# Recurrence: stacked high and low values, value matmuls of both halves together, stores from ScalarE's queue

## What was changed

The values are loaded once more from HBM, by four transfers a tile, so that the 32 rows of each bank stand twice in 64 partitions. ScalarE makes from them a rounded copy, negated in the second 32 rows (`scale=sign`), and a copy that is zero in the first 32 rows (`scale=is_low`); GpSimd adds the two, which gives the high part above the low part. One matmul of 64 rows then spreads both, where two of 32 rows did. The spreads of both halves of a unit stand one behind the other, ahead of the two context chunks. The bonus term is multiplied and added by VectorE, in place of ScalarE, GpSimd and eight matmuls with the identity. The stores of the context go from ScalarE's queue, and each of the three value chunks has a buffer of its own. The context of the last two sequences is projected in the first turn of channel mixing (that of the last one was there before), and the weights `w_fv` and `w_q` are loaded after all context stores. Several buffers have new places; that part of the diff is left out.

```diff
-            for ct in range(CT):
+            def load_values(T):
+
+                g, ct = divmod(T, CT)
+                sp.wait_ge(v_pads_set.sem, v_pads_set.per)
+                if T > 0:
+                    sp.wait_ge(v_lo_set.sem, T)
+                src = rec_mid[1, ct, :, g * GT:(g + 1) * GT - 1].rearrange("(h p r) n -> p r h n", h=HALF, p=2)
+                for p in range(2):
+                    for d in range(2):
+                        row = 64 * p + 32 * d
+                        sp.dma_start(v_dup[row:row + 32, :, 1:GT], src[p]).then_inc(v_in.sem, 16)
+
+            load_tile(0, 0)
+            load_values(0)
+            for ct in range(1, CT):
                 load_tile(0, ct)
             store_rec(GROUPS - 1)
 
...
             sp.wait_ge(rec_stored.sem, 80 * GROUPS)
             for m in range(2):
                 sp.dma_start(w_ctx[m][2], rows(w_kv[m])).then_inc(weights_in[5 + m].sem, 16)
-            for s in range(2):
-                load_ctx(s)
-            for n in range(4):
-                sp.dma_start(w_off_s[n][2], rows(w_off[n])).then_inc(weights_in[n].sem, 16)
+            load_ctx(0)
 
             for T in range(TILES):
+                if T + 1 < TILES:
+                    load_values(T + 1)
+                if T == 0:
+                    load_ctx(1)
+                if 4 <= T < 7:
+                    sp.dma_start(w_off_s[T - 4][2], rows(w_off[T - 4])).then_inc(weights_in[T - 4].sem, 16)
                 if 2 <= T < SEQS:
 
                     sp.wait_ge(ctx_full.sem, ctx_full.at(T - 2))
                     load_ctx(T)
                 if T > 0:
-                    for m in range(CT):
-                        store_ctx_keys(T - 1, m)
                     store_y(T - 1)
-                    for n in range(3):
-                        store_ctx_values(T - 1, n)
             store_y(TILES - 1)
...
             load_x3(0)
-            for m in range(CT):
-                store_ctx_keys(SEQS - 1, m)
             load_yg(1)
+            load_x3(1)
+
+            sp.wait_ge(ck_stored.sem, 16 * CT * SEQS)
             for n in range(3):
-                store_ctx_values(SEQS - 1, n)
+                sp.wait_ge(cv_stored[n].sem, 16 * SEQS)
+            sp.dma_start(w_off_s[3][2], rows(w_off[3])).then_inc(weights_in[3].sem, 16)
             sp.dma_start(w_off_s[4][2], rows(w_q)).then_inc(weights_in[4].sem, 16)
-            load_x3(1)
...
-                for i in (2 * h, 2 * h + 1):
-                    rows_i = slice(32 * i, 32 * i + 32)
-                    mm(bank[i][:, 0:GT], pick_r[rows_i, q, :], v_hi2[T % 2][rows_i, :], start=True, stop=False)
-                    last = mm(bank[i][:, 0:GT], pick_r[rows_i, q, :], v_lo2[T % 2][rows_i, :], start=False, stop=True)
+                for j in range(2):
+                    rows_j = slice(64 * j, 64 * j + 64)
+                    last = mm(bank[2 * h + j][:, 0:GT], pick_r[rows_j, q, :], v_pair[T % 2][rows_j, h, :], start=True, stop=True)
                 last.then_inc(vals_full.sem, 1)
...
                 for i in range(4):
-                    last = mm(bank[4][32 * i:32 * i + 32, 0:GT], window[:, col:col + 32], ring[X % RING][:, i, :], start=q == 0, stop=False)
-                if q == 3:
-                    pe.wait_ge(bonus_ready.sem, T + 1)
-                    for i in range(4):
-                        last = mm(bank[4][32 * i:32 * i + 32, 0:GT], ident[:, 32 * i:32 * i + 32], bonus, start=False, stop=True)
+                    last = mm(bank[4][32 * i:32 * i + 32, 0:GT], window[:, col:col + 32], ring[X % RING][:, i, :], start=q == 0, stop=q == 3)
                 last.then_inc(summed.sem, 1)
 
             def sum_bonus(T):
                 pe.wait_ge(rk_ready.sem, T + 1)
...
-                    pe.wait_ge(bonus_out.sem, T)
+                    pe.wait_ge(bonus_ready.sem, T)
                 mm(bank[5][:, 0:GT], f_ones[:, T % CT, :], rk, start=True, stop=True).then_inc(bonus_full.sem, 1)
...
                     for h in range(HALF):
                         spread_values(U, h)
-                        if U >= QUADS:
+                    for h in range(HALF):
+                        if QUADS <= U < ALL_UNITS - QUADS:
                             context(U // QUADS - 1, U % QUADS * HALF + h)
                 if U >= SUM_LAG:
...
                 if g is None:
-                    ctx_keys(SEQS - 1, 0)
+                    ctx_keys(SEQS - 2, 0)
...
+                    if g == 0:
+                        pe.wait_ge(off_lo.sem, off_lo.at(0, 4))
                     for ct in range(CT):
...
                 if g is None:
-                    ctx_keys(SEQS - 1, 2)
-                    ctx_keys(SEQS - 1, 3)
+                    ctx_keys(SEQS - 2, 3)
+                    ctx_values(SEQS - 2, 0, (0, 1, 2, 3))
...
-                    for i in (1, 2):
+                    for m in range(CT):
+                        ctx_keys(SEQS - 1, m)
+                    for i in range(3):
                         ctx_values(SEQS - 1, i, (0, 1, 2, 3))
                 if g is not None:
...
-            def keep_y(T):
-
-                act.wait_ge(summed.sem, QUADS * (T + 1))
-                if T >= 2:
-                    act.wait_ge(y_stored[T % 2].sem, 16 * (T // 2))
-                af(y_out[:, T % 2, :], bank[4][:, 0:GT], ACT.Copy).then_inc(y_ready.sem, 1)
-
-            def keep_bonus(T):
-
+            def high_v(T):
+
+                act.wait_ge(v_in.sem, 16 * 4 * (T + 1))
                 if T > 0:
-                    act.wait_ge(summed.sem, QUADS * T)
-                act.wait_ge(bonus_full.sem, T + 1)
-                af(bonus, bank[5][:, 0:GT], ACT.Copy).then_inc(bonus_out.sem, 1)
-
-            def high_v(T):
-
-                act.wait_ge(tile_in[T % CT].sem, 32 * (T // CT) + 32)
-                if T >= 2:
-                    act.wait_ge(vals_full.sem, vals_full.at(QUADS * (T - 1) - 1))
-                af(v_hi2[T % 2][:, 1:GT], rec_in[T % CT][:, 1, 0:GT - 1], ACT.Copy).then_inc(v_hi_set.sem, 1)
+                    act.wait_ge(v_lo_set.sem, T)
+                af(v_hi, v_dup, ACT.Copy, scale=sign).then_inc(v_hi_set.sem, 1)
+                af(v_low, v_dup, ACT.Copy, scale=is_low).then_inc(v_hi_set.sem, 1)
...
             def keep_ctx_values(s, n):
 
-                p, before = n % 2, s if n == 1 else 2 * s + n // 2
-                if before > 0:
-                    act.wait_ge(cv_stored[p].sem, 16 * before)
+                if s > 0:
+                    act.wait_ge(cv_stored[n].sem, 16 * s)
                 act.wait_ge(ctx_full.sem, ctx_full.at(s, CT + n + 1))
                 w = min(KT_W, CTXE - n * KT_W)
-                af(v_out[p][0:w, :], bank[6 + (s * CHUNKS + CT + n) % 2][0:w, :], ACT.Copy).then_inc(ctx_kept.sem, 1)
+                af(v_out[n][0:w, :], bank[6 + (s * CHUNKS + CT + n) % 2][0:w, :], ACT.Copy).then_inc(ctx_kept.sem, 1)
+
+            def store_ctx(s, i):
+
+                act.wait_ge(ctx_kept.sem, ctx_kept.at(s, i + 1))
+                if i < CT:
+                    act.dma_start(k_mid[s, :, i, :], k_out[i]).then_inc(ck_stored.sem, 16)
+                else:
+                    act.dma_start(v_mid[s, :, i - CT, :], v_out[i - CT][0:KT_W, :]).then_inc(cv_stored[i - CT].sem, 16)
...
             high_v(0)
-            for U in range(ALL_UNITS + SUM_LAG):
+            for U in range(ALL_UNITS):
                 T, q = divmod(U, QUADS)
                 if U < ALL_UNITS:
                     for h in range(HALF):
                         start_states(U, h)
+                    for h in range(HALF):
                         slot = q * HALF + h
-                        if T > 0 and slot < CT:
+                        if 0 < T < TILES - 1 and slot < CT:
                             keep_ctx_keys(T - 1, slot)
-                        if T > 0 and slot >= 5:
+                        if 0 < T < TILES - 1 and slot >= 5:
                             keep_ctx_values(T - 1, slot - 5)
+                        if 0 < T < TILES - 1 and slot not in (0, 5):
+                            store_ctx(T - 1, slot - 1 if slot < 5 else slot - 2)
+                        if 1 < T < TILES and slot == 0:
+                            store_ctx(T - 2, CHUNKS - 1)
                     if q == 0 and T + 1 < TILES:
                         high_v(T + 1)
                     if q == 1:
                         split_ctx(T)
-                if q == 2:
-                    if T > 0:
-                        keep_y(T - 1)
-                    if T < TILES:
-                        keep_bonus(T)
                 if U in (2, 3):
                     high_ctx_w(U - 2)
                 n, turn = divmod(U - (GROUPS - 1) * UNITS, 3)
-                if 0 <= n < 4 and turn == 2:
+                if 0 <= n < 3 and turn == 2:
 
                     await_weights(act, "off", n)
                     af(w_off_s[n][0], w_off_s[n][2], ACT.Copy).then_inc(off_hi.sem, 1)
...
+            def put_ctx_keys(s, m):
+                keep_ctx_keys(s, m)
```

(143 more changed lines are left out.)

## What the kernel has to compute

```python
def step(s, inp):                      # a scan over L = 100 tokens, 16 sequences
    k_l, v_l, w_l, r_l = inp
    a = k_l[..., :, None] * v_l[..., None, :]
    out = jnp.einsum('bhs,bhst->bht', r_l, faaaa * a + s)
    s_new = a + w_l[..., None] * s
    return (s_new, out)
...
x = x + y * g @ Wo.T                   # y: the outputs of the scan, normalised by head
...
h = jnp.concatenate([x, latents], axis=1)       # here x is the context, latents the result above
kv = (h @ kv_w + kv_b).reshape(b, p + k_len, NH, DH, 2)
kmat, v = (kv[..., 0], kv[..., 1])
```

## Baseline

| what | value |
|---|---|
| median of 3 runs | 1863.73 us (1857.46 to 1867.64) |
| the profiled execution, its own time | 1861.4 us |
| its span in the profile | 1859.6 us |
| TensorE matmul busy | 1680.1 us (90%) |
| TensorE weight loads busy | 1297.0 us (70%) |
| VectorE busy | 1050.0 us (56%) |
| ScalarE busy | 716.2 us (39%) |
| GpSimd busy | 519.3 us (28%) |
| mean DMA rate | 89 GB/s |

### One profiled run, no edit

The page is one execution under the profiler, slowest core; times in us unless marked ns, Lnnn a source line. Parts: engine busy times, 40 slices in busy tenths (PEclk is TensorE's granted clock), DMA queues, the critical chain, the costliest instruction groups (busy, mean ns, idle before and its releaser), DMA issues.

```text
span 1859.6 us, 26751 instructions
## 1 busy us (share of the span) xinstructions
PE 1680.1 (90%) x10608; PEld 1297.0 (70%) x10608; DVE 1050.0 (56%) x1788; ACT 716.2 (39%) x1487; POOL 519.3 (28%) x262
## 2 busy tenths in 40 slices
PE   4799999599999999989898877999998779999998
PEld 2678779366666666567787774666655558988998
DVE  3735624577788788756556535777777634322221
ACT  2343442322232233314424325777777623211211
POOL 0513404577877777600000011101000001111111
PEclk7698897699999999989998888999999879999999
DMA  4021222724334333321211214434333340201010
GB/s 161 18 89 38 70 87 75 255 88 138 109 115 140 116 116 107 106 84 52 89 53 36 99 57 127 114 102 118 113 93 92 130 170 1 71 1 71 0 36 18
DMA packets 115042, 165.27 MB, mean 89 GB/s; under 512 B 25072, under 2 KB 95344, under 8 KB 114928
## 3 DMA queue, kind: packets, MB, share of 16 engines
q1 hardware_dynamic: 113120, 162.07, 26.9%
q10 hardware_dynamic: 1808, 1.62, 0.3%
HBM read 106.78 MB, written 56.89 MB: 88 GB/s over the span
## 4 chain that ended last, share of the span: by engine, by line
PE 77%; DVE 9%; DMA 6%; issue 4%; ACT 2%; POOL 2%; SPq 0%; DVEq 0%; ACTq 0%; POOLq 0%
PE ps_all L728 18%; PE ps_all L730 16%; PE ps_all L729 16%; PE ps_all L1052 5%; DMA val_sb<-v_mid 4%; PE ps_all L1041 3%; PE ps_all L1125 3%; PE ps_all L828 2%; PE ps_all L816 2%; PE ps_all L1067 2%; DVE masked_s L1887 2%; PE ps_all L817 1%; PE ps_all L759 1%; DVE ring L1738 1%; DMA res_in<-x_mid 1%
## 5 line engine op out<-in xcount | busy, mean ns | idle before, releaser
L1606 POOL TENSOR_TENSOR ring<-ring,rec_in 128x1600 f32<-128x1600 f32 x64 | 232.6, 3634 | 106.2 <-DVE ring L1738 106.1
L1738 DVE TENSOR_TENSOR_SCAN ring<-rec_in,ps_all 128x400 f32<-128x400 f32 x256 | 238.7, 974 | 8.5
L1887 DVE CUSTOM_DVE_ANT_0 masked_s<-ps_all,mask_r 100x472 f32<-100x472 f32 x256 | 150.9, 646 | 98.0 <-PE ps_all L1041 98.0
L1729 DVE TENSOR_TENSOR ps_all<-rec_in,ps_all 128x792 f32<-128x792 f32 x128 | 124.5, 973 | 113.2 <-ACT ps_all L1273 113.1
L1456 ACT ACTIVATE probs<-masked_s,row_min 100x472 f32<-100x472 f32 x256 | 173.4, 679 | 36.1 <-DVE row_min L1887 35.9
L1641 POOL TENSOR_TENSOR hid_hi<-hid,one 128x400 fp32r<-128x400 f32 x64 | 54.7, 855 | 363.0 <-ACT hid L1525 363.0
L1951 DVE TENSOR_TENSOR hid_lo<-hid,hid_hi 128x400 fp32r<-128x400 f32 x64 | 36.8, 575 | 200.3 <-POOL hid_hi L1641 200.3
L1052 PE MATMUL ps_all<-heads_sb,probs 100*124 100x100 f32 x1024 | 124.4, 262 | 23.2 <-DVE pT L1892 23.0
L1525 ACT ACTIVATE hid<-ps_all,vec 128x400 f32<-128x400 f32 x64 | 38.1, 596 | 258.2 <-PE ps_all L730 258.2
L1052 PEld LDWEIGHTS ps_all<-heads_sb,probs 100*124 100x124 f32 x1024 | 98.8, 143 | 51.8 <-DVE pT L1892 43.5
L1555 POOL TENSOR_TENSOR mixed_raw<-mixed_raw,ext 128x1600 f32<-128x1600 f32 x16 | 68.0, 4280 | 210.1 <-DVE mixed_raw L1692 210.1
(11 more groups left out here) (286 smaller groups left out, 4220.2 us busy)
## 6 DMA issues: line engine op xcount, KB each, us to landing
rec_mid<-rec_out SPq DMA_DIRECT2D x16, 800.0 KB, 3.6
rec_in<-rec_mid SPq DMA_DIRECT2D x16, 800.0 KB, 4.5
v_mid<-v_out SPq DMA_DIRECT2D x48, 248.0 KB
val_sb<-v_mid SPq DMA_DIRECT2D x16, 744.0 KB
k_mid<-k_out SPq DMA_DIRECT2D x64, 182.0 KB, 3.4
key_sb<-k_mid SPq DMA_DIRECT2D x16, 728.0 KB
ctx_raw<-ctxT SPq DMA_DIRECT2D x16, 722.0 KB, 8.2
w_raw<-w_mlp SPq DMA_DIRECT2D x8, 1024.0 KB, 10.2
```

The lines of the kernel that those rows point to most:

```text
L1606: tt(ring[U % RING], ring[U % RING], spread(rec_in[T % CT][:, 2, :], 1, 4), ALU.mult).then_inc(weighed.sem, 1)
L1729: v.tensor_tensor(vals, spread(by_seq(rec_in[ct][:, 0, :])[:, :, 0:LEN - 1], 1, 2), vals, ALU.mult).then_inc(outer_ready.sem, 1)
L1738: last = v.tensor_tensor_scan(ring[U % RING][:, i, :], w, bank[i][:, 0:GT], 0.0, ALU.mult, ALU.add)
L1887: v.tensor_tensor_reduce(masked_s[a][0:LEN, :], bank[a][0:LEN, 0:KEYS], mask_r[s % 2][0:LEN, :], 1.0, MASKED, ALU.add, ALU.min, accum_out= ...
```

## Timing with the edit

Slower: a run takes 1.5% more time than it did.

The changed kernel took 1891.28 us as the median of 4 runs (1880.29 to 1898.41), the kernel before 1860.6 us on the same chip (4 runs, 1856.49 to 1867.64): a ratio of 1.015, 95% interval 1.0116 to 1.0184, so 1.5% slower. Run again later, beside the kernel before on one chip, the same kernel took 1881.09 us (6 runs) against 1866.35 us (10 runs): 1.0081, interval 1.0049 to 1.0113. The profiled execution has a span of 1896.6 us and is the slowest of its four.

A forecast was written before the change was run, and what follows sets the result against it. It took TensorE as the limit before (27.2 us a tile), VectorE with ScalarE's delay as that after (25.7 us). Its terms, -21 - 3 - 7 + 8 + 8 = -15 us, gave 1849 us, range 1832 to 1867.

The forecast's parts named there:

- shorter tiles of the recurrence: Recurrence tiles that also project context: 1.5 us saved on each of 14 tiles, 21 us in all.
- the last tile without context: Last tile of the recurrence, which has no context projections: 3 us saved.
- a wait for a store of values that goes away: In the recurrence: a 7.3 us wait for the store of values goes, since each chunk has its own buffer; counted -7 us.
- the front: Start of the recurrence: first values transferred only after the projections, with tile loads queued behind; about 8 us lost.
- the moved context with the late weights behind the recurrence: After the recurrence: one more context, about 16 us of TensorE, partly hidden, costs 8 us with the late weight loads.
- The steady tile: Recurrence tile: 25.7 us after 27.2; TensorE needs 24.5, VectorE about 24.3 plus 1.4 for ScalarE's work before start values.
- The strongest way to the other side: ScalarE's queue holds VectorE 1.5 us longer a tile and the moved context is hardly hidden: 1878 us; chance of slower 0.09.

## Review

### Why the prediction was wrong

It said 1849 us, 15 us faster than the kernel before, with a range of 1832 to 1867 us. Measured were 1891.28 us and, when timed again, 1881.09 us, which is 30.7 and 14.7 us slower than the kernel before. Its sum had five terms: shorter tiles of the recurrence -21 us, the last tile without context -3, a wait for a store of values that goes away -7, a later start of the recurrence (the front) +8, and the moved context with the late weights behind the recurrence +8. In the two traces the tiles but the last gave -16.5 us, the store's wait among them, the last tile -3.5, the front +24.5 and what stands behind the recurrence +14.1.

**The main cause of the loss is SyncE's queue, held at the start of the recurrence.** The changed kernel puts the reload of the values, with its wait for two pad columns that GpSimd clears only after the whole projection phase, ahead of the last group's stores in the same queue. Before, those stores went out as their results were ready, and the context weights were issued at 341.2 us; now the weights are issued at 361.1 us, and the second tile's values behind them. ScalarE takes up these values before it writes the first tile's next start states, so it stood 27.45 us, and VectorE's scans of the first tile with it. The first tile's output is 24.5 us later (392.3 to 416.8 us). With the pads cleared early, and nothing else changed, it was stored at 397.1 us, and the kernel took 1858.0 us beside 1857.3 us of the kernel before: no slower at all. With the same hold in the kernel before, and nothing else of the change, that kernel became 1.0% slower, 1874.65 us against 1857.25 us. The Trainium skill, page "DMA: Bandwidth & Descriptors", section "Anatomy of one DMA — SWDGE (gpsimd) path", which is told of another issuing path, says that the DMA engines do not wait on semaphores, and that a wait happens on the sequencer that issues. The trace of SyncE's queue agrees: it issued nothing from 314 us until 337.25 us, and all five stores of 800 KB behind the wait only from 342.3 us, where the kernel before had issued four of them from 319.0 us on and the last at 337.6 us.

**The front, put at +8 us, was +24.5 us: this step failed.** The prediction knew that the first values come by a transfer issued only after the projections, and had only the tile loads queue behind it. The stores and the weights, which stand behind it in the same queue, and the second tile's values behind those, were not followed to their reader. With the hold gone 4.8 us of the 24.5 remain. The chain puts them down to the reload itself, whose second transfer is waited for there for 9.84 us; this was not tried alone.

**The steady tile was right.** Forecast were 25.7 us a tile after 27.2, with VectorE as the limit; measured are 25.4 us in eight tiles. TensorE is busy for 24.1 us of such a tile after 27.3, where 24.5 were forecast. VectorE's scans and products take 90.7 us of four tiles, 22.7 us each, and the two bonus operations 0.58 us each, 1.15 us a tile. It waits 5.9 us in four tiles for the start states, 1.5 us a tile, behind ScalarE's two copies of 0.96 and 0.95 us; the forecast had 1.4 us. The last tile, forecast at 3 us less, took 23.6 us after 27.1.

**But five tiles missed it.** Three were 26.3 to 28.0 us long, because the load of 1 MB of weights was issued just ahead of the context's load. That context then took 13.7 to 15.9 us to land, and ScalarE, whose queue holds the start states too, waited for it. With the context issued first all three took 25.4 us. Two more took 26.6 and 27.2 us. ScalarE also rounds weights in them, in copies of 1.9 us, but a third such copy, at 699.6 us, lengthened no tile; the cause of these two was not tried and stays open. In all the recurrence gave 19.9 us from the first to the last output, where 31 were counted for it.

**The wait of 7 us for the store of values was mis-sized.** It was read whole off one piece of the chain. The tile with it took 28.4 us and its neighbours 27.1 to 27.3, so its removal was worth about 1.2 us. ScalarE had such a wait in nearly every tile of the kernel before, 71.8 us in 14 waits, and TensorE, the limit there, had other chunks to go on with: it was idle for 1.0 us of the 28 us around the one on the chain.

**Behind the recurrence +8 us became +14.1 us.** The moved context cost little: `w_fr` came 4.3 us later for about 16 us of matmuls. They fill TensorE's gaps, 50.2 us busy in 59.3 us before and 60.7 in 63.5 us after, and the granted clock of the stretch rose from 0.86 to 0.96. Put back into the last tile the context gave 5 us behind the recurrence and cost 1.5 us in the tile. The late weights cost 9.8 us: `w_fv` is now loaded late, and its low part is made by VectorE only behind the gating of y, at 888.5 us, though ScalarE had the high part at 875. Made earlier in VectorE's order, with no earlier load, it was first used 29.0 us after `w_fr` in place of 35.8 us. That is 6.8 of the 9.8 us. For the rest the chain has ScalarE's rounding of `w_fv`, 1.8 us, which the kernel before did in the recurrence.

**The strongest way to the other side had the wrong mechanism.** It had ScalarE's queue hold VectorE 1.5 us longer in every tile and the moved context hardly hidden, which gave 1878 us. That is 3 us from the second timing by luck: the undisturbed tiles did not show the first, and of 16 us of context only 4.3 showed. ScalarE's queue did hold VectorE where its data came late, in the first tile and in three later ones.

**What stays open.** The marks up to the first scores differ by 17.5 us, but the first timing gave 30.7 us. The profiled execution, the slowest of its four, lost 15.9 us in attention, whose matmuls and copies are the same. In the eight profiled executions of all these kernels this stretch took 342.2 to 359.2 us. It is longer where TensorE waits longer for the loads of the values: 12.7 us of such waits in the shortest, 14.9 in the kernel before (343.3 us), 22.6 in the longest. It does not follow the front: two kernels with the late front took 342.2 and 344.5 us, and the kernel that was fastest of all, with an early one, 354.7 us. Why those loads land later in some executions was not isolated, so why the first timing lost 13 us more than these marks show stays open.

With the hold, the two orders and the moved context mended, the kernel took 1850.5 us, 0.8% less than the kernel before (interval 0.4% to 1.1%). That is the 15 us of the forecast, but not by its sum: the recurrence then gave 23 us, not 31, and the front cost 4.7 us, not 8.

### What to carry to other kernels

When a transfer is put into a queue, follow every transfer behind it to its reader, and ask what the new wait depends on: a wait on a trifle, here two columns of zeros, holds megabytes. Check also what each engine does just before a late operand's first use, since a load may be early enough and its conversion still stand in the wrong place of a queue. The length of a piece of the chain of waits is not what its removal gives: compare the period of the tile that has it with its neighbours', and look whether the same wait stands in tiles where it costs nothing.

### What the runs showed of the hardware

- Filling TensorE's idle time with work is cheap twice over: about 16 us of context matmuls (the context of both sequences keeps TensorE busy for 32.6 us there) moved into a stretch of 59.3 us lengthened it by 4.3 us, and the granted clock of the stretch went from 0.86 to 0.96 of full speed, as a mean of the two levels, 1.2 and 2.4 GHz. With the context back in the recurrence it was 0.88. The Trainium skill, page "TensorE: Matmul & The Clock Gate", section "What's actually happening", says that the throttled state is the default and that activity releases it; the three stretches agree.
- A matmul of 64 rows and 400 columns took about as long as one of 32 rows: 428 ns on average in the four undisturbed tiles, where the two of 32 rows that it replaces had 446 and 337 ns. In busy time the spreads fell from 6.4 us a tile to 3.1 us (12.5 us in four tiles).
- Two loads issued within 3 us of each other, 1 MB ahead of 722 KB, had the second land after 13.7 to 15.9 us; the median of that load was 8.2 us in the kernel before. With the 722 KB issued first, no such wait stood on the chain of those tiles.
